# A graph attention layer: aligned rows in DRAM, empty rows skipped, coefficients picked with the node, XW stored ahead of the first half's copy

### What is the reference?

```python
# x (2048, 128), adj (2048, 2048), W (128, 128), a (1, 256), all float32
h = relu(layernorm(x))
XW = h @ W
s_col, s_row = XW @ a[0, :128], XW @ a[0, 128:]
den = exp(leaky_relu(s_row[:, None] + s_col[None, :], 0.01))
num = adj @ den
att = where(num != 0, den / num, 0)
out = x + adj @ (att @ XW)
```

### Which lines change?

The rows of `adj_t` have 1,024 values, 4,096 bytes, with no values behind them and no row of zeros. The scale and bias of each place of a step are picked with the node's number, by one float32 matmul of 96 columns per tile instead of two bfloat16 ones of 32, and lie in `slot_gp` and `slot_np`. Places without a node get a number beyond the table, and the indirect DMA skips them by its bounds check. So `den` no longer waits for its gather, and it runs 5 steps ahead instead of 3. The sort of the weights is done in three bfloat16 parts, the spread of two quarters of the sorted weights moves into steps 1 and 2, the last transpose of adj from step 2 to step 0, and the XW store stands ahead of the eight stores of the first half.

```diff
-    DEN_LEAD = 3
+    DEN_LEAD = 5
-    HX = H + 2
-    ROWS = 1 + N + 2 * T
-    FIRST_CARRY = 1 + N
-    H1_TURN = {2: T - 1}
+    SKIP = 4 * N
+    WSORT = 3
+    H1_TURN = {0: T - 1}
+    W_BC_AT = {1: 2, 2: 3}
-        adj_t = [nc.dram_tensor(f"adj_t{h}", (ROWS, HX), F32, kind="Internal").ap() for h in range(2)]
+        adj_t = [nc.dram_tensor(f"adj_t{h}", (N + 2 * T, H), F32, kind="Internal").ap() for h in range(2)]
-        big = sb("big", [P, T, 2 * HX])
-        ring = sb("ring", [P, RING, 2 * HX])
+        big = sb("big", [P, T, N])
+        ring = sb("ring", [P, RING, N])
...
+            sp.wait_ge(xw_sb, XW_BANKS)
+            sp.dma_start(xw_dram.rearrange("(t p) f -> p t f", p=P), table[:, :, 0:FO]).then_inc(xw_stored, 16)
             sp.wait_ge(adj_sb, T // 2 * C)
-            sp.wait_ge(values_ok, 4)
             for k in range(PIECES):
                 store_piece(0, k)
-            sp.wait_ge(xw_sb, XW_BANKS)
-            sp.dma_start(xw_dram.rearrange("(t p) f -> p t f", p=P), table[:, :, 0:FO]).then_inc(xw_stored, 16)
...
-                    in_offset=bass.IndirectOffsetOnAxis(ap=slot_idx[:, s:s + 1], axis=0)).then_inc(gathered[k], 16)
+                    in_offset=bass.IndirectOffsetOnAxis(ap=slot_idx[:, s:s + 1], axis=0),
+                    bounds_check=N + 2 * T - 1, oob_is_err=False).then_inc(gathered[k], 16)
...
             for t in range(T):
-                for k, v in enumerate((pick_lo, pick_hi)):
-                    last = nc.tensor.matmul(ps[:, 3, 0:S], pick_row[:, t, :], v[:, t, :],
-                                            start=(t == 0 and k == 0), stop=(t == T - 1 and k == 1))
+                last = nc.tensor.matmul(ps[:, 3, 0:3 * S], pick_row[:, t, :], pick_step[:, t, :],
+                                        start=(t == 0), stop=(t == T - 1))
...
-                act.wait_ge(gathered[k], 16 * (g // HALF_RING + 1))
+                if g == G:
+                    act.wait_ge(w_bc_ok, 2)
...
                 nc.scalar.activation(den_now[:, k, :], w_bc[:, bass.ds(J * P, P)], ACT.Relu,
-                                     bias=half_slots[k][:, H + 1:HX], scale=half_slots[k][:, H:H + 1]).then_inc(den_ok, 1)
+                                     bias=slot_np[:, s:s + 1], scale=slot_gp[:, s:s + 1]).then_inc(den_ok, 1)
...
+            V.tensor_tensor(slot_idx[:], block_of[:], ps[:, 3, 0:S], ALU.subtract).then_inc(slots_ok, 1)
+            V.scalar_tensor_tensor(out=slot_gp[:], in0=begins[:], scalar=row_flag[:, 0:1], in1=ps[:, 3, S:2 * S],
+                                   op0=ALU.mult, op1=ALU.add).then_inc(slots_ok, 1)
+            V.scalar_tensor_tensor(out=slot_np[:], in0=begins[:], scalar=row_flag[:, 1:2],
+                                   in1=ps[:, 3, 2 * S:3 * S], op0=ALU.mult, op1=ALU.subtract).then_inc(slots_ok, 1)
```

More of the change, by code:

```diff
@@ L98, in sem @@
             return ctx.enter_context(nc.semaphore(name))
-        adj_t = [nc.dram_tensor(f"adj_t{h}", (ROWS, HX), F32, kind="Internal").ap() for h in range(2)]
-        adj_t_rows = [v[1:1 + N, :].rearrange("(t p) i -> p t i", p=P) for v in adj_t]
+        adj_t = [nc.dram_tensor(f"adj_t{h}", (N + 2 * T, H), F32, kind="Internal").ap() for h in range(2)]
+        adj_t_rows = [v[0:N, :].rearrange("(t p) i -> p t i", p=P) for v in adj_t]
         xw_dram = nc.dram_tensor("xw_dram", (N, FO), F32, kind="Internal").ap()
         ps = ctx.enter_context(nc.psum_tensor("ps", [P, 8, CH], F32))
-        big = sb("big", [P, T, 2 * HX])
-        ring = sb("ring", [P, RING, 2 * HX])
+        big = sb("big", [P, T, N])
+        ring = sb("ring", [P, RING, N])
         row_bc = sb("row_bc", [P, N])
@@ L112, in build_gnn @@
         table = sb("table", [P, T, FA])
-        half_slots = [ring[:, k // 2, k % 2 * HX:(k % 2 + 1) * HX] for k in range(HALF_RING)]
+        half_slots = [ring[:, k // 2, k % 2 * H:(k % 2 + 1) * H] for k in range(HALF_RING)]
         def half_of(h, t, first=0, n=H):
-            return big[:, t, h * HX + first:h * HX + first + n]
+            return big[:, t, h * H + first:h * H + first + n]
         x_sb = reg_w[:, :].rearrange("p (t f) -> p t f", f=P)
[L120 to L123, removed]
+        lo_square = reg_w[:, 0:N // 2].bitcast(BF16).rearrange("p (t r) -> p t r", r=P)
+        node_in = reg_w[:, CH:CH + T * T].bitcast(BF16).rearrange("p (k t n) -> p k t n", t=T, n=T)
+        lo_hot = reg_w[:, N // 2:N].bitcast(BF16).rearrange("p (t r) -> p t r", r=P)
+        pick_step = reg_sq[:, 0:3 * T * S].rearrange("p (t n) -> p t n", n=3 * S)
+        pick_row = ring[:, 0, :].rearrange("p (t r) -> p t r", r=P)
         w_bc = reg_w
@@ L147, in build_gnn @@
         ones_short = sb("ones_short", [P, 2], BF16)
-        w_aug = sb("w_aug", [P, FA])
+        w_aug = row_bc[:, N // 2:N // 2 + FA]
         iota_step = sb("iota_step", [P, S])
@@ L161, in build_gnn @@
         gp_nat = sb("gp_nat", [P, T])
+        neg_gp = sb("neg_gp", [P, T])
         w_nat = sb("w_nat", [P, T])
+        w_rest = sb("w_rest", [P, T])
+        w_split = sb("w_split", [P, WSORT, T], BF16)
+        slot_gp = sb("slot_gp", [P, S])
+        slot_np = sb("slot_np", [P, S])
         w_sorted = sb("w_sorted", [P, T])
@@ L193, in build_gnn @@
         zeros = den_now[:, 2:4, :].rearrange("p k n -> p (k n)").bitcast(BF16)
-        sort_in = reg_sq[:, 3 * N // 4:N].rearrange("p (t n) -> p t n", n=2 * T)
+        sort_in = reg_sq[:, 3 * N // 4:3 * N // 4 + WSORT * T * T // 2].bitcast(BF16).rearrange(
+            "p (k t n) -> p k t n", t=T, n=T)
         stats = row_bc[:, 0:6 * T].rearrange("p (t n) -> p t n", n=6)
@@ L298, in _ @@
             for t, base, step, mult in ((iota_row, 0, 1, 0), (iota_low, -P, 1, 0), (iota_step, 0, 1, 0),
-                                        (iota_tile, 0, P, 0), (iota_one, 1, 1, 0), (node, 0, P, 1), (prow, 0, 0, 1),
-                                        (prow_one, 1, 0, 1)):
+                                        (iota_tile, 0, P, 0), (iota_one, 1, 1, 0), (node, 0, P, 1),
+                                        (node_skip, SKIP, -P, -1), (prow, 0, 0, 1)):
                 nc.gpsimd.iota(t[:, :], pattern=[[step, t.shape[1]]], base=base, channel_multiplier=mult,
@@ L309, in _ @@
             pool.wait_ge(w_clamped, 1)
-            pool.wait_ge(hit_ok, 1)
-            for k, v in enumerate((w_nat, node)):
-                nc.gpsimd.tensor_tensor(sort_in[:, :, k * T:(k + 1) * T], wide[:, 0:T, :],
-                                        v[:].unsqueeze(2).broadcast_to((P, T, T)), ALU.mult).then_inc(sort_in_ok, 1)
+            nc.gpsimd.tensor_copy(w_split[:, 0, :], w_nat[:]).then_inc(w_part_ok, 1)
+            pool.wait_ge(w_part_ok, 1)
+            nc.gpsimd.tensor_tensor(w_rest[:], w_nat[:], w_split[:, 0, :], ALU.subtract).then_inc(w_part_ok, 1)
+            pool.wait_ge(w_part_ok, 2)
+            nc.gpsimd.tensor_copy(w_split[:, 1, :], w_rest[:]).then_inc(w_part_ok, 1)
+            pool.wait_ge(w_part_ok, 3)
+            nc.gpsimd.tensor_tensor(w_split[:, 2, :], w_rest[:], w_split[:, 1, :], ALU.subtract).then_inc(w_part_ok, 1)
+            pool.wait_ge(w_part_ok, 4)
+            pool.wait_ge(hit_ok, 1)
+            for k in range(WSORT):
+                nc.gpsimd.tensor_tensor(sort_in[:, k, :, :], wide[:, 0:T, :],
+                                        w_split[:, k, :].unsqueeze(2).broadcast_to((P, T, T)),
+                                        ALU.mult).then_inc(sort_in_ok, 1)
+            pool.wait_ge(lo_hot_ok, 1)
+            nc.gpsimd.tensor_tensor(node_in[:, 0, :, :], wide[:, 0:T, :],
+                                    prow[:].unsqueeze(2).broadcast_to((P, T, T)), ALU.mult).then_inc(node_in_ok, 1)
+            nc.gpsimd.tensor_tensor(node_in[:, 1, :, :], wide[:, 0:T, :],
+                                    iota_tile[:].unsqueeze(2).broadcast_to((P, T, T)), ALU.mult).then_inc(node_in_ok, 1)
             def gather_xw(J):
@@ L447, in _ @@
                     count_later(t)
+            turn_adj(T - 3)
             pe.wait_ge(bound_in_ok, 1)
             nc.tensor.matmul(ps[:, 1, 0:T], ones[:], bound_in, start=True, stop=True).then_inc(bound_done, 1)
-            turn_adj(T - 3)
             pe.wait_ge(shorts_ok, 2)
@@ L482, in _ @@
             pe.wait_ge(lo_hot_ok, 1)
-            pe.wait_ge(sort_in_ok, 2)
+            pe.wait_ge(sort_in_ok, WSORT)
             for t in range(T):
-                last = nc.tensor.matmul(ps[:, 1, 0:2 * T], lo_hot[:, t, :], sort_in[:, t, :],
-                                        start=(t == 0), stop=(t == T - 1))
+                last = nc.tensor.matmul(ps[:, 1, 0:WSORT * T].rearrange("p (k n) -> p k n", n=T), lo_hot[:, t, :],
+                                        sort_in[:, :, t, :], start=(t == 0), stop=(t == T - 1))
             last.then_inc(sorted_done, 1)
@@ L489, in _, with spread_w @@
             for t in range(T):
-                for k, v in enumerate((pick_lo, pick_hi)):
-                    last = nc.tensor.matmul(ps[:, 3, 0:S], pick_row[:, t, :], v[:, t, :],
```

(107 more changed lines are left out.)

43 lines of the change are left out of this document (18 added, 25 removed).

### Where does the old version spend its time?

The page is one execution under the profiler, slowest core; times in us unless marked ns, Lnnn a source line. Parts: engine busy times, 40 slices in busy tenths (PEclk is TensorE's granted clock), DMA queues, the critical chain, the costliest instruction groups (busy, mean ns, idle before and its releaser), DMA issues.

```text
span 387.4 us, 4565 instructions
## 1 busy us (share of the span) xinstructions
PE 322.6 (83%) x1435; PEld 164.8 (43%) x1435; DVE 218.9 (57%) x328; ACT 190.2 (49%) x291; POOL 89.2 (23%) x100
## 2 busy tenths in 40 slices
PE   7999879940494885549999999999989969998995
PEld 2797866840241322113444444443434334443442
DVE  3979689400051333436899999999999970001011
ACT  1628978110240112129998878849999960001100
POOL 2000001001536433433577443434100000000000
PEclk9999998885598999996999999999999989999998
DMA  7957999999749999993789988887584711113012
GB/s 265 415 196 269 376 386 259 239 214 227 280 172 307 293 315 322 346 335 138 253 291 329 304 298 298 296 281 266 180 311 134 245 55 54 56 54 108 0 51 57
DMA packets 26899, 89.85 MB, mean 232 GB/s; under 512 B 2670, under 2 KB 7164, under 8 KB 24828
## 3 DMA queue, kind: packets, MB, share of 16 engines
q1 hardware_dynamic: 16644, 54.63, 44.6%
q0 software_dynamic: 9728, 34.67, 27.1%
q10 hardware_dynamic: 504, 0.27, 0.3%
HBM read 70.39 MB, written 19.18 MB: 231 GB/s over the span
## 4 chain that ended last, share of the span: by engine, by line
PE 57%; DMA 25%; DVE 6%; ACT 4%; issue 3%; SPq 2%; ACTq 1%; POOL 0%; DVEq 0%; POOLq 0%
PE ps L520 22%; PE ps L551 15%; PE ps L531 13%; DMA ring<-adj_t,slot_idx 13%; DMA adj_t<-big 9%; PE ps L358 3%; SPq L249 2%; ACT big L610 2%; DMA adj_t<-reg_sq 2%; DMA reg_w<-in_x 2%; DVE big L928 1%; DVE reg_w L779 1%; PE ps L403 1%; PE ps L412 1%; PE ps L420 1%
## 5 line engine op out<-in xcount | busy, mean ns | idle before, releaser
L520 PE MATMUL ps<-ring,den_now 128*128 128x512 f32 x256 | 127.4, 629 | 46.1 <-ACT den_now L686 43.2
L928 DVE SCALAR_TENSOR_TENSOR big<-big,goes_on,ps 128x1024 f32 x64 | 81.8, 1278 | 77.8 <-PE ps L520 77.5
L520 PEld LDWEIGHTS ps<-ring,den_now 128*128 128x128 f32 x256 | 47.2, 198 | 118.1 <-issue 83.7
L331 POOL DMA_INDIRECT ring<-adj_t,slot_idx x64 | 65.0, 1015 | 128.3 <-PE ps L520 79.1
L686 ACT ACTIVATE den_now<-reg_w,ring 128x128 f32 x64 | 30.8, 485 | 73.7 <-DMA ring<-adj_t,slot_idx 50.6
L551 PE MATMUL ps<-big,row_bc 128*128 128x512 f32 x128 | 58.0, 608 | 5.0 <-issue 3.7
L531 PE MATMUL ps<-big,table 128*128 128x512 f32 x128 | 60.0, 592 | 0.0
L945 DVE TENSOR_TENSOR big<-reg_n,reg_sq 128x1024 f32<-128x1024 f32 x32 | 39.1, 1221 | 7.0 <-ACT reg_sq L704 7.0
L937 DVE SCALAR_TENSOR_TENSOR reg_n<-row_bc,w_inv,big 128x1024 f32<-128x1024 f32 x32 | 41.0, 1282 | 1.5
L700 ACT ACTIVATE reg_sq<-big 128x1024 f32<-128x1024 f32 x32 | 33.7, 1052 | 16.0 <-DVE big L945 10.8
L551 PEld LDWEIGHTS ps<-big,row_bc 128*128 128x128 f32 x128 | 24.5, 194 | 36.0 <-issue 34.4
(11 more groups left out here) (167 smaller groups left out, 187.1 us busy)
## 6 DMA issues: line engine op xcount, KB each, us to landing
adj_t<-big SPq DMA_DIRECT2D x16, 1026.0 KB, 18.7
ring<-in_adj SPq DMA_DIRECT2D x16, 1024.0 KB, 6.9
big<-adj_t SPq DMA_DIRECT2D x32, 512.0 KB, 5.6
xw_dram<-table SPq DMA_DIRECT2D x1, 1024.0 KB, 31.2
ring<-adj_t,slot_idx POOLq DMA_INDIRECT x64, 6.7
out<-ring SPq DMA_DIRECT2D x4, 256.0 KB, 2.3
table<-xw_dram,node_sorted POOLq DMA_INDIRECT x16, 13.3
adj_t<-den_now ACTq DMA_DIRECT2D x4, 32.0 KB, 9.9
```

The costliest lines, as they stand in the source:

```text
L331: nc.gpsimd.indirect_dma_start(out=half_slots[k], out_offset=None, in_=adj_t[h], in_offset=bass.IndirectOffsetOnAxis(ap=slot_idx[:, s:s + ...
L520: nc.tensor.matmul(ps[:, b + c, :], den_now[:, k, :], half_slots[k][:, c * CH:(c + 1) * CH], start=True, stop=True).then_inc(num_done, 1)
L928: V.scalar_tensor_tensor(out=part, in0=part, scalar=goes_on[:, s:s + 1], in1=ps[:, b:b + HC, :].rearrange("p b n -> p (b n)"), op0=ALU.mul ...
```

### How long did it take before?

| | before |
|---|---|
| median of 3 runs | 390.33 us (389.86 to 391.07) |
| the profiled execution's own time | 389.18 us |
| its span in the profile | 387.4 us |
| granted TensorE clock, mean | 0.944 |
| TensorE matmul busy | 322.6 us (83%) |
| VectorE busy | 218.9 us (57%) |
| ScalarE busy | 190.2 us (49%) |
| DMA | 89.85 MB, mean 232 GB/s |

### What was predicted before the run?

The prediction took DMA to bound the first half's copy and the 22 steps before the first product. It summed 390.3 - 20 (gathers) - 2 (coefficients) + 5 (XW store) - 8 (aligned rows) = 365 us, and forecast 364, range 348 to 377.

### Faster or slower?

Change in run time: -9.9%.

| | before | changed |
|---|---|---|
| median | 390.41 us (389.86 to 391.07) | 351.84 us (350.44 to 352.92) |
| ratio, 95% interval | | 0.9009 [0.8965, 0.9054] |
| span in the profile | 387.4 us | 348.5 us |
| granted TensorE clock, mean | 0.944 | 0.971 |
| DMA | 89.85 MB | 73.51 MB |

The account below looks back on a forecast made before the run.

Parts of the forecast that it names:

- two stretches bound by DMA: Ahead of the steady pipeline: first half's copy, 59.96 to 94.90 us, and 22 slot steps to the first product, 81.5 us.
- The gathers' 20 us: In the 22 steps: empty rows no longer fetched cut gathers by 6.2 MB, 20 us at 305 GB/s, all on the path.
- TensorE's 48 us: In the 22 steps: TensorE needs 38 us, plus about 10 for the second half's transposes and carries; DMA stays above that.
- The aligned rows' 8 us: Both halves' copies: rows at multiples of 4,096 bytes may be faster; no row of the profile priced it, 8 us allowed.
- The XW store's 5 us: Ahead of the first half's copy: the XW store, 1.05 MB at 221 GB/s, now stands in front and adds 5 us.
- The 2 us for coefficients that no longer wait for a gather: In the 22 steps: ScalarE's coefficients no longer wait for gathered rows, saving 2 us more.
- The way to slower: Skipped rows cost DMA as much as fetched ones, alignment brings nothing, XW's 5 us remain: 395 us; chance of slower 0.03.

### Why the time fell, and where the prediction was right or wrong

The main cause is that the rows stored to DRAM have 4,096 bytes instead of 4,104. Rows of 4,104 bytes, 4,104 bytes apart, were stored at 213 to 221 GB/s with all DMA engines busy; rows of 4,096 bytes go at about 400. With only the rows put back to 4,104 bytes, everything else as changed, the kernel took 385.6 us, where in the same series the kernel before took 393.7 and one equal to the changed kernel but for an offset of 8 bytes 351.9: 34 of the 42 us between these two; beside the changed kernel itself the kernel before had taken 390.4 us. With the empty rows fetched as well, the rows are worth even more, 392.2 against 351.6 us. About half of it lies in the first half's copy, for which the first gather waits: with 4,104 bytes in that copy alone the kernel took 368.5 us, and the first gather started at 101.9 us instead of 83.8. The other half lies in the 22 steps from the first gathered step to the first attention product, beside which the second half is copied: 71.3 us with the old rows and 56.3 without. There ScalarE, which also makes the coefficients, waited 14.7 us for rows of XW that came late behind the slow copy, and had no such wait with the second half's copy at 4,096 bytes.

Point by point:

- **What bounds the kernel where the change acts.** The prediction named two stretches bound by DMA, the first half's copy and the 22 steps up to the first product, and a steady pipeline that the change leaves alone. That held for the kernel before, and the gain came there: it is 13.7 us ahead of the first step, 25 us in the steps, and 0.2 us behind them.
- **The gathers' 20 us.** The prediction priced the bytes no longer fetched, 6.2 MB, at the 305 GB/s of the stretch and put all of it on the path. This is the step that failed, and with it what stood behind it, that the DMA engines would still keep the stretch from TensorE's time. With the empty rows fetched again and nothing else changed, the kernel took 351.6 us, no more than with them skipped. The 305 GB/s were not what the DMA engines can move but what they moved while about half of their time went into slow stores (by estimate 38 of 81.5 us, 8.4 MB at 221 GB/s). Once the stores run at 400 GB/s, the full gathers fit into TensorE's time (from 116 to 145 us DMA share 1.01 at 402 GB/s, TensorE busy for 26.8 of 29 us). Beside old rows the skipping was worth 6.6 us (392.2 against 385.6), not 20.
- **TensorE's 48 us.** The prediction had TensorE need 48 us for the 22 steps and did not expect the stretch to come down to that. TensorE was busy for 54.2 us of the 56.3 that the stretch took in the changed kernel: the need was put 6 us too low, and it is TensorE, not DMA, that bounds the stretch now.
- **The aligned rows' 8 us.** The prediction said that no row priced them, and allowed 8 us for both copies; they are worth 34. The term was mis-sized by a factor of four, and the trace of the kernel before had a hint at it: from 45 to 58 us, while adj was still loaded, the DMA engines moved 392 GB/s at a share of 1.00, and from 60 to 75 us, in the copy, 241 at 1.09. That could still have been stores against loads, but two rates at one full share mean that the packets of the slower one are dear. 8.4 MB at 400 instead of 221 GB/s are 21 instead of 38 us for each copy, 17 apiece. That is what the runs showed for the first copy (368.5 against 351.9 us), and what is left for the second.
- **The XW store's 5 us.** Right in kind and nearly in size: with the store behind the copy again the kernel took 348.2 us, and 351.9 with it ahead, in one series: 3.7 us. The prediction priced it at the 221 GB/s of the old copy.
- **The 2 us for coefficients that no longer wait for a gather.** From the first gather to the first step it was 6.3 us before and 4.7 after, 1.6 us. Nothing isolates the rest; with rows and skipping both undone the kernel was 0.4% (1.8 us, interval 0 to 3) faster than before, with the cost of the XW store's place in it, 3.7 us where it was measured, so all the other edits together are worth some 5 us.
- **The sum.** 364 us was forecast, within 348 to 377, and 351.8 measured. The mechanism was half right, and that the time lies in the range is in part luck: two errors, 20 us too many for the gathers and 26 too few for the rows, went in opposite directions. It shows in the places. For the 22 steps the prediction had 22 us and a share of the 8, and 25 were measured, but the fast second copy brought most of them (57.2 us with the empty rows fetched, 56.3 with them skipped). Ahead of the first step it had a loss of 5 us against the rest of the 8, and 13.7 were gained.
- **The way to slower.** A skipped row could have cost as much as a fetched one. It does not: with the gathers' packets unchanged at 9,728, their queue took 98 us of 16 engines with the empty rows fetched and 54 with them skipped, all else alike. It did not matter to the time.

What exactly is dear about 4,104 bytes was narrowed down, not settled. It is not the address at which a row begins or ends, since a copy shifted by 8 bytes as a whole took 351.9 us. It is not the layout of the tiles on the chip (351.9 us with shifted tiles). It is not that a row is longer than 4,096 bytes (351.6 us with 4,160). It is not reading at that distance either: with gathers of 4,096 bytes from rows 4,104 bytes apart, beside a copy of rows of 4,096, the DMA engines moved 386 GB/s. What is left, in the store, is a length, or a distance between rows, with 8 bytes over a multiple of 64; the two were not tried apart, and no multiple between 8 and 64 was tried.

The Trainium skill, in "DMA: Bandwidth & Descriptors", section "How a descriptor splits into AXI transactions", has a descriptor cut into transactions of 256 bytes and one for what is left over. By that account, as an estimate from the page, 4,104 bytes from a multiple of 256 are 16 full transactions and one of 8 bytes, 129 beats of 32 bytes instead of 128, and at most 136 where a row begins elsewhere, since the bytes from the boundary below are counted too: a loss of 1 to 6%. The runs differ: the store of such rows took about 1.9 times as long (213 GB/s against 402 with 4,160 bytes), so the measurement decides. The page's rule would also put one more transaction on every row of the copy that is shifted by 8 bytes; one beat in 128, by estimate 0.2 us in a copy of 21 us, is too little for these runs to show (351.9 us against 351.8).

### What carries over to other kernels?

Where the DMA share is full, compare the GB/s of the stretch with those of another full stretch of the same trace before pricing bytes: if one moves 400 and the other 220, ask first what makes the packets dear. Two scalars packed behind a row to save a transfer can cost far more than they save; pad what is stored to a multiple of 64 bytes, as 4,096 and 4,160 are; whether a smaller multiple would do was not tried. Bytes taken off a full DMA queue are only worth what the next limit, here TensorE's steps (54.2 of 56.3 us busy), leaves of them, and a transfer that nobody needs soon belongs behind the one that everybody waits for.

### What did the hardware show that was not expected?

- Stores of rows of 4,104 bytes, 4,104 bytes apart, ran at 213 to 221 GB/s at a full share; of 4,096 and 4,160 bytes at 404 and 402. The piece of the first copy that landed last took 33.4 us from issue to landing against 16.8 and 17.4.
- A copy in which every row of 4,096 bytes begins 8 bytes off cost nothing that shows (351.9 us against 351.8), in the store and in the gathers.
- Gathers that read 4,096 bytes from rows 4,104 bytes apart were not slow: 386 GB/s at a full share, beside a store of rows of 4,096 bytes.
- Rows that the indirect DMA skips by its bounds check still leave a packet in the record (9,728 with and without skipping). Of all the kernel's packets 6,530 are under 512 bytes with skipping and 2,562 when the empty rows are fetched; the difference, 3,968, is twice the 1,984 empty node places of a half. GpSimd's issue of one gather took 990 ns, as the median, in the kernels with the bounds check, whether or not rows were skipped, and 937 in the kernel before, without it.
